# The full LSTM state written straight into its history, and tables loaded one stage earlier

**Profiler page.** How to read it: one execution, slowest core, us unless ns; L and a number is a source line. 1 busy time by engine, 2 the same in 40 slices (tenths; PEclk the granted TensorE clock), 3 DMA queues, 4 the chain that set the end, 5 groups by cost and what they waited for, 6 DMA issues and landing times.

```text
span 4893.6 us, 191850 instructions
## 1 busy us (share of the span) xinstructions
PE 4664.3 (95%) x79648; PEld 3793.6 (78%) x79648; DVE 3397.8 (69%) x14449; ACT 2646.2 (54%) x8224; POOL 1718.5 (35%) x1983
## 2 busy tenths in 40 slices
PE   9998999999999999999999999999999999999887
PEld 8996777778777777877777787777877777776666
DVE  4445777777777777777777777777777777776554
ACT  2233555555555555555555555555555555556665
POOL 0002333333334343333334333333333434334452
PEclk5556999999999999999999999999999999999999
DMA  4001323323332332333233333324223322324341
GB/s 151 28 21 56 88 84 114 90 87 96 112 89 88 118 91 79 96 116 88 85 115 89 87 104 104 89 88 125 84 79 108 114 79 86 122 80 118 110 138 51
DMA packets 313083, 458.67 MB, mean 94 GB/s; under 512 B 213408, under 2 KB 240672, under 8 KB 298912
## 3 DMA queue, kind: packets, MB, share of 16 engines
q1 hardware_dynamic: 312224, 446.52, 30.0%
HBM read 380.26 MB, written 66.19 MB: 91 GB/s over the span
## 4 chain that ended last, share of the span: by engine, by line
PE 60%; DVE 15%; issue 8%; POOL 4%; ACT 4%; POOLq 0%; DVEq 0%; ACTq 0%
PE mm L907 14%; PE gates L189 13%; PE st L1019 7%; PE gates L181 6%; PE pt L1046 4%; PE st L946 3%; DVE qk L1379 3%; PE tt L919 3%; PE pt L960 3%; DVE qk L1365 3%; POOL va L810 2%; PE pt L1054 2%; DVE pr L1415 2%; PE dd L976 2%; PE st L988 2%
## 5 line engine op out<-in xcount | busy, mean ns | idle before, releaser
L795 POOL TENSOR_TENSOR turned<-raw,rotl 128x256 f32<-128x256 f32 x768 | 705.4, 934 | 1561.1 <-ACT raw L1137 1266.6
L907 PE MATMUL mm<-wqkv,xa 128*128 128x512 f32 x2304 | 1155.2, 613 | 12.8 <-DVE xa L1303 8.6
L189 PE MATMUL gates<-hp,whp 128*128 128x6 bf16 x28672 | 848.4, 165 | 21.7 <-DVE hp L234 21.7
L189 PEld LDWEIGHTS gates<-hp,whp 128*128 128x128 bf16 x28672 | 790.2, 96 | 48.7 <-DVE hp L234 29.0
L196 ACT ACTIVATE state<-gsum 128x16 f32<-128x16 f32 x896 | 196.1, 219 | 939.5 <-DVE gsum L204 933.2
L1188 ACT ACTIVATE pr<-st,nb,qn 128x128 f32<-128x128 f32 x1536 | 688.3, 463 | 12.2 <-DVE nb L1403 11.3
L181 PEld LDWEIGHTS gates<-hp,whp 128*128 128x128 bf16 x14336 | 423.4, 96 | 208.4 <-DVE hp L219 114.1
L907 PEld LDWEIGHTS mm<-wqkv,xa 128*128 128x128 f32 x2304 | 380.2, 191 | 240.1 <-issue 219.7
L181 PE MATMUL gates<-hp,whp 128*128 128x2 bf16 x14336 | 486.0, 163 | 83.2 <-DVE hp L219 83.2
L204 DVE TENSOR_REDUCE gsum<-gates 128x16 f32<-128x48 f32 x896 | 183.2, 204 | 487.3 <-PE gates L189 487.2
L803 POOL TENSOR_TENSOR qn<-ss,power 128x8 f32<-128x8 f32 x192 | 327.1, 1704 | 497.5 <-DVE ss L1374 488.4
(11 more groups left out here) (133 smaller groups left out, 9815.6 us busy)
## 6 DMA issues: line engine op xcount, KB each, us to landing
wqkv<-in_Wqkv SPq DMA_DIRECT2D x288, 512.0 KB, 4.3
w<-in_W SPq DMA_DIRECT2D x48, 1408.0 KB, 6.2
wo<-in_Wo SPq DMA_DIRECT2D x48, 1024.0 KB, 5.0
w<-in_W SPq DMA_DIRECT2D x48, 768.0 KB, 4.5
kT<-k_windows SPq DMA_DIRECT2D x96, 256.0 KB, 5.7
va<-v_windows SPq DMA_DIRECT2D x96, 256.0 KB, 5.8
k_windows<-kT SPq DMA_DIRECT2D x96, 256.0 KB, 4.1
v_windows<-vb SPq DMA_DIRECT2D x96, 256.0 KB, 4.5
```

Source lines behind the costliest of these rows:

```text
L189: last = nc.tensor.matmul(g[:, m * PARTS * BATCH:(m + 1) * PARTS * BATCH], self.whp[:, p, k, m * P:(m + 1) * P], self.hp[:, k, :, :].rearr ...
L795: ins = nc.gpsimd.tensor_tensor(dst[:, :, a, :], src[:, :, 1 - a, :], tab[:, :, a, :].broadcast_to([P, 8, HALF]), ALU.mult)
L907: ins = nc.tensor.matmul(mm[c % 2][:, :], shifted(xa, y.b, k), wqkv[:, c, k, :], start=(k == 1), stop=(k == 0))
```

**Timings so far.**

| what | value |
|---|---|
| median of 3 runs | 4895.98 us (4887.45 to 4899.65) |
| the profiled execution's own time | 4895.37 us |
| its span from first to last instruction | 4893.6 us |
| TensorE busy | 4664.3 us, 95% |
| VectorE busy | 3397.8 us, 69% |
| ScalarE busy | 2646.2 us, 54% |
| GpSimd busy | 1718.5 us, 35% |
| granted TensorE clock, mean | 0.952 |

**Computes.**

```python
def step(carry, xw_t):
    prev_h, prev_c = carry
    a = xw_t + prev_h @ Wh
    i, f, o = sigmoid(a[:, :H]), sigmoid(a[:, H:2*H]), sigmoid(a[:, 2*H:3*H])
    g = tanh(a[:, 3*H:])
    next_c = f * prev_c + i * g
    next_h = o * tanh(next_c)
    return (next_h, next_c), next_h
...
# each layer (x is 2 x 1024 x 256, half of its columns shifted by one token ahead of each part):
q, k = l2norm(q) * q_scale, l2norm(k) * k_scale      # 16 heads of 64
q = q * cos * scale + rotate_half(q) * sin * scale   # rotary, k with 1 / scale
out = softmax(8 q k^T, masked to own and previous window of 64) v
x = x + out @ Wo
x = x + (a * gelu(gate)) @ W2 + b2                   # a, gate from layernorm(x) @ W1 + b1
```

**Modification.** The full h is written straight to its place in the history (`full(t)`), still doubled, and the second part and the rest are computed from there. The write of its own (`h_keep`, and the last line of `on_dve`) goes, with its semaphore. `from_history` multiplies by 0.5 as it copies, and waits on the count that the second part raises. Masks, rotary tables and the first scales get their memory outside the stages, and their loads move from the head of SP's queue in the layer stage into the LSTM stage, behind the weights and ahead of the stores of zeros. The clears of `kT`, `va`, `xb` and `mx` go, and that of `xa` shrinks to one column for each batch row.

```diff
+    def full(self, t):
+        return self.hist[:, bass.ds(t, 1), :].rearrange("p a n -> p (a n)")
...
     def on_dve(self, nc, dve, t, g, go):
-        state, uv, hp, h32, oc = self.state, self.uv, self.hp, self.h32, self.OC
+        state, uv, hp, h32, oc = self.state, self.uv, self.hp, self.full(t), self.OC
...
-        nc.vector.tensor_scalar(self.hist[:, bass.ds(t, 1), :].rearrange("p a n -> p (a n)"), h32[:, :], 0.5, None, ALU.mult).then_inc(self.history, 1)
...
     def dve_full(self, nc, dve, t):
-        nc.vector.scalar_tensor_tensor(self.h32[:, :], self.state[:, 0:HC], 1.0, self.tcell[:, :], ALU.add, ALU.mult).then_inc(self.h_chain, 1)
+        nc.vector.scalar_tensor_tensor(self.full(t), self.state[:, 0:HC], 1.0, self.tcell[:, :], ALU.add, ALU.mult).then_inc(self.h_chain, 1)
...
-    def dve_keep(self, nc, dve, t):
-        nc.vector.tensor_scalar(self.hist[:, bass.ds(t, 1), :].rearrange("p a n -> p (a n)"), self.h32[:, :], 0.5, None,
-                                ALU.mult).then_inc(self.history, 1)
...
                 sp.dma_start(w[:, :], src[0, :, :]).then_inc(landed, 16)
+            sp.dma_start(mask3[:, :, :], masks).then_inc(cst_in, 16)
+            sp.dma_start(rot[:, :, :].rearrange("p t (a d) -> p t a d", a=4), rotary.rearrange("(t p) a d -> p t a d", p=P)).then_inc(cst_in, 16)
+            sp.dma_start(scales[:, :], qk_scales[0:1, :].partition_broadcast(P).rearrange("p a n -> p (a n)")).then_inc(sc_in, 16)
             sp.wait_ge(zeroed, 2)
...
-            sp.dma_start(mask3[:, :, :], masks).then_inc(cst_in, 16)
-            sp.dma_start(rot[:, :, :].rearrange("p t (a d) -> p t a d", a=4), rotary.rearrange("(t p) a d -> p t a d", p=P)).then_inc(cst_in, 16)
-            load_scales(0)
             load_steps(0, LEAD)
...
-            nc.gpsimd.memset(kT[:, :, :, :], 0.0).then_inc(cleared, 1)
-            nc.gpsimd.memset(va[:, :, :], 0.0).then_inc(cleared, 1)
-            nc.gpsimd.memset(xa[:, :, :, :], 0.0).then_inc(cleared, 1)
-            nc.gpsimd.memset(xb[:, :, :, :], 0.0).then_inc(cleared, 1)
-            nc.gpsimd.memset(mx[:, :], 0.0).then_inc(cleared, 1)
+            nc.gpsimd.memset(xa[:, :, KT - 1, 0:1], 0.0).then_inc(cleared, 1)
...
-                dve.wait_ge(lstm.history, c * TILE + TILE)
+                dve.wait_ge(lstm.h_chain, 2 * (c * TILE + TILE))
                 for k in range(KT):
-                    x_in.inc(nc.vector.tensor_copy(own(xa, b, k), lstm.hist[:, bass.ds(c * TILE, TILE), k * BATCH + b]))
+                    x_in.inc(nc.vector.tensor_scalar(own(xa, b, k), lstm.hist[:, bass.ds(c * TILE, TILE), k * BATCH + b], 0.5, None, ALU.mult))
...
-                h_keep()
```

More of the change, by code:

```diff
@@ L95, in __init__ @@
         self.h_hi, self.h_chain, self.h_rest, self.h_parts = sem("h_hi"), sem("h_chain"), sem("h_rest"), sem("h_parts")
-        self.history = sem("history")
     def on_pe(self, nc, pe, t, g, go, ident, xw_t):
@@ L163, in on_dve @@
         nc.vector.scalar_tensor_tensor(hp[:, :, 0, :], pairs(state[:, 0:HC]), 1.0, pairs(self.tcell[:, :]), ALU.add, ALU.mult).then_inc(self.h_hi, 1)
[L164 removed]
+        nc.vector.scalar_tensor_tensor(h32, state[:, 0:HC], 1.0, self.tcell[:, :], ALU.add, ALU.mult).then_inc(self.h_chain, 1)
         dve.wait_ge(self.h_hi, t + 2)
         dve.wait_ge(self.h_chain, 2 * t + 1)
[L167 to L168 removed]
+        nc.vector.tensor_tensor(hp[:, :, 1, :], pairs(h32), hp[:, :, 0, :], ALU.subtract).then_inc(self.h_chain, 1)
+        nc.vector.tensor_tensor(pairs(self.hrest[:, :]), pairs(h32), hp[:, :, 0, :], ALU.subtract).then_inc(self.h_rest, 1)
         dve.wait_ge(self.h_chain, 2 * t + 2)
@@ L222, in dve_full @@
     def dve_full(self, nc, dve, t):
-        nc.vector.scalar_tensor_tensor(self.h32[:, :], self.state[:, 0:HC], 1.0, self.tcell[:, :], ALU.add, ALU.mult).then_inc(self.h_chain, 1)
+        nc.vector.scalar_tensor_tensor(self.full(t), self.state[:, 0:HC], 1.0, self.tcell[:, :], ALU.add, ALU.mult).then_inc(self.h_chain, 1)
     def dve_second(self, nc, dve, t):
         dve.wait_ge(self.h_chain, 2 * t + 1)
-        nc.vector.tensor_tensor(self.hp[:, :, 1, :], pairs(self.h32[:, :]), self.hp[:, :, 0, :], ALU.subtract).then_inc(self.h_chain, 1)
+        nc.vector.tensor_tensor(self.hp[:, :, 1, :], pairs(self.full(t)), self.hp[:, :, 0, :], ALU.subtract).then_inc(self.h_chain, 1)
     def dve_rest(self, nc, dve, t):
-        nc.vector.tensor_tensor(pairs(self.hrest[:, :]), pairs(self.h32[:, :]), self.hp[:, :, 0, :], ALU.subtract).then_inc(self.h_rest, 1)
+        nc.vector.tensor_tensor(pairs(self.hrest[:, :]), pairs(self.full(t)), self.hp[:, :, 0, :], ALU.subtract).then_inc(self.h_rest, 1)
     def dve_third(self, nc, dve, t):
@@ L257, in build_program @@
         weights = [(w, src, sem(f"w_in{n}")) for n, (w, src) in enumerate(((wo, Wo), (w1, W1), (w2, W2)))]
+        rot = sb("rot", [P, CHUNKS, 4 * DHEAD])
+        scales = sb("scales", [P, 4 * DHEAD])
+        mask3 = sb("mask3", [P, 3, TILE], BF16)
+        cst_in, sc_in = sem("cst_in"), sem("sc_in")
+        tables = (rot, scales, mask3, rotary, qk_scales, masks, cst_in, sc_in)
         lstm = Lstm(sb, sem)
@@ L263, in build_program, with lstm_stage @@
         v_dram = nc.dram_tensor("v_windows", (DEPTH, BATCH, WINDOW, INNER), F32, kind="Internal").ap()
-        lstm_stage(nc, sb, sem, lstm, x_cols, h0_cols, Wx, Wh, b_cols, layer_vecs, identity, ident, ident16, vecs, wqkv, Wqkv, wq_in, weights,
+        lstm_stage(nc, sb, sem, lstm, x_cols, h0_cols, Wx, Wh, b_cols, layer_vecs, identity, ident, ident16, vecs, wqkv, Wqkv, wq_in, weights, tables,
                    xw_dram, k_dram, v_dram)
-        layer_stage(nc, sb, sem, lstm, x_cols, qk_scales, rotary, masks, ident, ident16, vecs, wqkv, Wqkv, wq_in, weights, xw_dram, k_dram, v_dram, out)
-def lstm_stage(nc, sb0, sem0, lstm, x_cols, h0_cols, Wx, Wh, b_cols, layer_vecs, identity, ident, ident16, vecs, wqkv, Wqkv, wq_in, weights,
+        layer_stage(nc, sb, sem, lstm, x_cols, tables, ident, ident16, vecs, wqkv, Wqkv, wq_in, weights, xw_dram, k_dram, v_dram, out)
+def lstm_stage(nc, sb0, sem0, lstm, x_cols, h0_cols, Wx, Wh, b_cols, layer_vecs, identity, ident, ident16, vecs, wqkv, Wqkv, wq_in, weights, tables,
                xw_dram, k_dram, v_dram):
@@ L321, in steps @@
                     one_step(it * UNROLL + (SPELL + u), u % 2)
+        rot, scales, mask3, rotary, qk_scales, masks, cst_in, sc_in = tables
         block = ctx.enter_context(nc.Block("lstm"))
@@ L453, in _, with layer_stage @@
             steps(dve, lambda t, u: lstm.on_dve(nc, dve, t, ps[u], po[u]), lambda n, i: None)
-def layer_stage(nc, sb0, sem0, lstm, x_cols, qk_scales, rotary, masks, ident, ident16, vecs, wqkv_, Wqkv, wq_in, weights, xw_dram, k_dram, v_dram, out):
+def layer_stage(nc, sb0, sem0, lstm, x_cols, tables, ident, ident16, vecs, wqkv_, Wqkv, wq_in, weights, xw_dram, k_dram, v_dram, out):
     with ExitStack() as ctx:
@@ L482, in layer_stage @@
         xw_rest = sb("xw_rest", [P, SLOTS, XW32])
-        rot = sb("rot", [P, CHUNKS, 4 * DHEAD])
+        rot, scales, mask3, rotary, qk_scales, masks, cst_in, sc_in = tables
         rotl = sb("rotl", [P, BATCH, 4, DHEAD])
-        scales = sb("scales", [P, 4 * DHEAD])
-        mask3 = sb("mask3", [P, 3, TILE], BF16)
         mask_first = sb("mask_first", [P, 1, TILE], BF16)
@@ L525, in layer_stage @@
         gates = pb("gates")
-        cst_in, sc_in, cleared = sem("cst_in"), sem("sc_in"), sem("cleared")
+        cleared = sem("cleared")
         xres_in, stored = [sem("xres_in0"), sem("xres_in1")], [sem("stored0"), sem("stored1")]
@@ L637, in passes @@
                 last_layer(c, c * DEPTH + (DEPTH - 1), recur)
-        NCLEAR = 9
+        NCLEAR = 5
         block = ctx.enter_context(nc.Block("layers"))
@@ L1354, in h_third @@
                 def h_third(): one("h_third", lstm.dve_third)
-                def h_keep(): one("h_keep", lstm.dve_keep)
                 @present
```

8 lines of the change are left out of this document (removed).

**Outcome.** Faster: a run takes 0.83% less time than it did.

The changed kernel takes 4852.8 us (median of 4 runs, 4852.0 to 4853.9), the kernel before 4896.8 (4887.5 to 4899.7): ratio 0.9917, 95% interval 0.9905 to 0.9928. The span of the profiled execution falls from 4893.6 to 4850.5 us, by 43.1.

The account below looks back on a forecast made before the run. TensorE, busy 95%, was taken as the bound, so only its waits count; from 4895.4 us, -10.8 (late wait), +2.0 (loop) and -4.6 (handover) give 4882.0 us; own range 4876 to 4889, 8-in-10 range 4864 to 4899.

Parts of the forecast that it names:

- The late wait: TensorE's wait for h's high part at a slot's step 8: 0.75 to 0.61 us, 77 times, -10.8 us.
- The early wait: TensorE's wait for h's high part at a slot's step 3: stays at 0.31 us, counted 0.
- rival 2: Blocked rotary sum gets between GpSimd's copy and table product, nearly the whole late wait goes: 4835 us; chance 0.08.
- rival 3: At the early wait GpSimd's two products go ahead of VectorE's rotary product: 42 us slower, 4924 us; chance 0.12.
- The stretched write: Removed write beside GpSimd's rotary products, listed with 0.69 us instead of 0.16, ahead of step 4: counted 0, bound 5 us.
- The upper bound of the layers' term: In the layers, the gain if the late wait goes altogether: 77 x 0.75 = 58 us.
- The loop: End of LSTM stage, 20 looped steps: register operations for history addresses add 0.10 us a step, +2.0 us, bounds 0 to 3.4.
- The handover: From LSTM stage to layers: fewer clears start the layers 5.3 us earlier, less a 0.7 slip: -4.6 us, bounds 3.8 and 5.3.
- the multiplies out of the history: At the handover, multiplies replace four same-size copies that take 0.82 us: counted 0, with half of that either way.
- The slip of 0.7: First slot: VectorE's first rotary product slips 0.7 us because the split of the LSTM inputs ends at 434.1.

Follow-up runs that it names:

- the filled kernel with two writes: Changed kernel plus two old-form writes ahead of the floor of rotary piece 3 and eight bf16 filler matmuls inside the late wait: 4861.9 us.
- the run with the sum moved ahead: Changed kernel with the sum of rotary piece 3 put ahead of the late step's gate sum on VectorE: 4834.1 us.
- the tables alone: Changed kernel with the writes of h kept, so early tables and missing clears alone: 4891.0 us, ratio 0.9998.
- the two writes: Changed kernel plus two old-form writes into a scratch tile at the old places ahead of the floor of rotary piece 3, no filler: 4892.2 us.
- the filled kernels: Eight filler matmuls inside the late wait, added to the changed kernel with two writes put back (4861.9 us) and to the kernel before (4882.5 us).
- the two exchanges ahead of it: Changed kernel with rotary piece 3's sum ahead of the gate sum (4834.1 us), then also piece 2's floor behind h's third part (4828.3 us).

**Why the prediction was wrong.**

**The late wait** was right in place, mechanism and size: -10.8 forecast, 11.1 measured by the filled kernel with two writes, waits of 0.60 us in 77 slots.

**The early wait** stayed at 0.31, as forecast. Neither rival 2 nor rival 3 came about: the blocked sum still ends behind the table product, and the early wait has not grown.

**The stretched write, counted at 0, is the step that failed.** The prediction put it so: "at most some 0.06 us reach step 4, and TensorE hardly waits there. I count 0 (bound 84 x 0.06 = 5 us gained)". It was worth 15.3 us. The first half failed because it kept the gate product in its place and took GpSimd's two products for one block. They are two (the first to 2529.01, the second from 2528.97): with the write gone the gate product gets through as the one hands over to the other, and only the cell update is left behind it; 0.2 of the 0.53 us come out at the high part. The second half failed because it trusted the list of waits, where step 4 has none.

By the Trainium skill (SBUF — State Buffer, Who interferes with whom) a VectorE instruction with two inputs in SBUF contends with a GpSimd instruction that reads SBUF, and the ports that they share are an exclusive lock. The cell update at 0.65 us, the gate product at 1.07 and the second part at 0.58 agree with it. A GpSimd power also reads SBUF, though, and beside it (from 2501.59 for 1.63 us in the changed kernel) the second part, the rest and the third part of h took 0.16, 0.15 and 0.16 us: there the rows don't show the contention that the rule would have. In the run with the sum moved ahead, the power that starts while the sum runs (2504.96) is listed with 2.01 us instead of 1.64, so a power isn't free of the lock either; what part of it holds the lock stays open.

**A sentence in the first part failed with it**: "a change moves the layers only by making these waits shorter or longer". There are two more ways. A wait can hide in the records of pipelined matmuls, as in step 4. And a shorter wait can keep the clock up: 10.9 us that no term of the sum held. The prediction has no word on the clock; the table ahead of it gives a mean over the run, in which drops of a few us don't show. Either miss alone would have left the time inside the range (4882.0 - 15.3 = 4866.7, 4882.0 - 10.9 = 4871.1); both together didn't. By the Trainium skill (Perfetto Trace Analysis, its opening note) the busy time of matmuls is a bad metric for how close a kernel is to its roofline, because matmuls are pipelined. This case gives a reason more for caution: 31.4 us went out of TensorE's busy time without one matmul going, part of them the hidden wait and part the clock.

**The upper bound of the layers' term**, 77 x 0.75 = 58 us, was too low for the same reason. From the first matmul of the late step to its last group it was 1.48 us before (2451.30 to 2452.78) and is 0.43 without the wait: 77 x 1.05 = 81 us.

**The loop** was sized at +2.0 and came to +1.0, 0.05 us a step: from the third part of its first step to that of its last it takes 55.78 us (371.84 to 427.62) and took 54.77 (372.02 to 426.79). The third part of the last step stands 0.8 us later than before. Only line 167 has the register operation of 57 ns (20 times); lines 170 and 171 have none.

**The handover** has about the right sum from wrong parts, which is luck. The clears end at 428.42, the start of the stage gains 4.74 at TensorE's first matmul (1.61 us behind the first clear instead of 6.35). Of the 5.3, some 0.5 are lost in the multiplies out of the history, counted at 0: all four take 1.90 us beside GpSimd's table products, the copies took 0.82. The slip of 0.7 didn't happen: the LSTM inputs, first on the queue now, are there within 2.1 us of their issue and not after 5.4, their split doesn't come ahead of TensorE's first matmul, and the rotary product comes 4.31 sooner where that matmul comes 4.06. What the first slot gains beyond that in these two traces, some 2 us, is clock: in 450 to 470 us it reaches its upper level sooner, and six matmuls of line 905 take 2.82 us where they took 4.26. So much changes from trace to trace without the change: the two other traces with the old start have the first early wait at 478.84 and 479.47, 1.0 to 1.7 us sooner than the profile before.

**The forecast's own range**, 4876 to 4889, doesn't come out of its bounds: 0.20 and 0.10 us in 77 slots with the bounds of loop and handover give 4874.7 and 4887.3. The time lies outside of both.

**The account**, by medians: 4893.4 - 4850.8 = 42.6, of which 10.9 clock in the layers, 15.3 step 4, 11.1 late wait; 5.3 are left for start and loop, where the traces show 5.3 in the mean and 3.7 to 6.7 from one to another. The terms come from different groups of runs, and the clock's alone is known to some 4 us, so that the sum closes this well is partly chance.

What stays open: the 84 early waits hang on the same lock (in the changed kernel the gate product ahead of one takes 0.69 us from 2496.24 and ends with a GpSimd product), and no run moved it. Open is also which late waits bring a drop of the clock. With waits of 0.74 us there were 7 in the profile of the kernel before, 4 with the tables alone and 21 with the two writes; with 0.60 there were none in four of six traces and one each in the others. The 21 come back at the same slots of each chunk (590, 1160, 1730 us). That it takes TensorE's standing still is what the filled kernels and the length of the waits point to; why these slots is not known.

**What to carry to other kernels.**

A wait that the profile doesn't list can still be there: compare the distance between the starts of two groups of matmuls with the same distance where nothing holds them, and price a wait by that, not by the idle time. When an instruction goes that stood in front of a shared lock, ask which instruction meets the lock next, and whether that one is nearer to the end of the chain; only moving the other engine's instruction out of the way took the late wait off the path (53 us for that edit, 75 with the two exchanges ahead of it). Look at the granted clock in short stretches behind each wait before costing it.

**What the runs showed that was not expected.**

- A filler of eight matmuls in an idle 0.74 us makes a kernel faster by 30.3 us in one case and 10.9 in another, through the granted clock; one drop to 1.2 GHz takes some 1.6 us (34.3 / 21, between the profiled executions).
- The group of 16 small matmuls that has waited for its operand is followed by the next group after 0.54 us; where it has not, after 0.40.
- The load of the LSTM inputs is there within 2.1 us as the first on its queue and after 5.4 behind three loads.
- The same write of 0.16 us costs nothing in eight places of a slot together, and 15.3 us over 84 slots in one other.
